# A graph row kept in one step, and ScalarE's keys and scores ahead of its exponentials

**Profile.** One profiled execution on the slowest core, in us unless ns is written; L12 is line 12 of the kernel. 1 busy time (PEld: TensorE's weight loads), 2 busy tenths in 40 slices (PEclk: granted clock), 3 DMA queues, 4 the chain that ended last, 5 costly groups with the idle time before them and its releaser, 6 DMA issues.

```text
span 4837.0 us, 54373 instructions
## 1 busy us (share of the span) xinstructions
PE 2818.0 (58%) x14056; PEld 2106.1 (44%) x14056; DVE 3424.0 (71%) x12471; ACT 1864.3 (39%) x4101; POOL 3210.0 (66%) x3340
## 2 busy tenths in 40 slices
PE   5444555555656755675566645674567556754667
PEld 4333444444445533454345524452345334543445
DVE  5677766665565777777777767786777777776774
ACT  3333343444444532353234423452245323442344
POOL 0765665544534677777777777777777777777774
PEclk9656777777778867897679967896689767986789
DMA  3443343333322333333333333333333333333332
GB/s 79 111 115 104 106 110 94 94 90 92 94 66 78 95 102 106 106 105 107 106 105 106 108 105 105 106 106 106 106 106 106 107 106 106 105 107 109 108 109 70
DMA packets 173873, 490.01 MB, mean 101 GB/s; under 512 B 55117, under 2 KB 62923, under 8 KB 170219
## 3 DMA queue, kind: packets, MB, share of 16 engines
q0 software_dynamic: 159744, 436.42, 31.5%
q1 hardware_dynamic: 13802, 49.92, 4.1%
HBM read 484.42 MB, written 1.70 MB: 101 GB/s over the span
## 4 chain that ended last, share of the span: by engine, by line
POOL 41%; issue 17%; PE 17%; DVE 14%; ACT 7%; DMA 3%; SPq 0%; POOLq 0%; DVEq 0%; ACTq 0%
POOL gath L419 41%; PE psO L556 5%; PE psS L578 5%; DVE psV L1096 4%; PE psO L495 3%; DMA gath<-in_kv_table,rowi 2%; DVE srow L916 2%; DVE rneg L1129 2%; ACT srow L692 1%; PE psT L537 1%; ACT short L790 1%; PE psT L481 1%; ACT srow L687 1%; DVE srow L925 1%; DMA srow<-in_adj 1%
## 5 line engine op out<-in xcount | busy, mean ns | idle before, releaser
L419 POOL DMA_INDIRECT gath<-in_kv_table,rowi x3328 | 3208.4, 964 | 1578.7 <-issue 994.9
L1096 DVE SCALAR_TENSOR_TENSOR psV<-gath,wmix,psV 128x256 f32<-128x256 f32 x2912 | 1397.9, 480 | 511.0 <-DMA gath<-in_kv_table,rowi 487.8
L556 PE MATMUL psO<-vals,prT 128*128 128x128 f32 x5616 | 988.4, 336 | 1298.4 <-ACT prT L641 1298.3
L556 PEld LDWEIGHTS psO<-vals,prT 128*128 128x128 f32 x5616 | 900.0, 245 | 1363.7 <-ACT prT L641 1274.7
L578 PE MATMUL psS<-keys,qT 128*128 128x512 f32 (+3 forms) x1568 | 859.3, 700 | 259.9 <-ACT keys L641 259.9
L641 ACT ACTIVATE prT<-psT 128x512 f32<-128x512 f32 (+3 forms) x979 | 510.8, 545 | 605.1 <-PE psT L537 468.4
L578 PEld LDWEIGHTS psS<-keys,qT 128*128 128x128 f32 x1568 | 316.7, 230 | 720.7 <-issue 264.5
L641 ACT ACTIVATE srow<-psS 128x512 f32<-128x512 f32 (+2 forms) x628 | 342.3, 553 | 432.2 <-PE psS L578 364.9
L726 ACT ACTIVATE fexp<-fin,fneg 128x16 f32<-128x16 f32 x208 | 64.0, 307 | 1070.1 <-DVE fneg L997 1070.0
L537 PE MATMUL psT<-ident,srow 128*128 128x128 f32 x2256 | 378.5, 302 | 0.0
L1129 DVE TENSOR_REDUCE rneg<-srow 128x1 f32<-128x3072 f32 (+25 forms) x162 | 324.7, 2005 | 50.6 <-ACT srow L641 50.6
(11 more groups left out here) (147 smaller groups left out, 4116.9 us busy)
## 6 DMA issues: line engine op xcount, KB each, us to landing
gath<-in_kv_table,rowi POOLq DMA_INDIRECT x3328, 2.8
srow<-in_adj SPq DMA_DIRECT2D x24, 1455.6 KB, 9.4
srow<-in_adj SPq DMA_DIRECT2D x23, 207.9 KB, 10.7
out_x<-xs SPq DMA_DIRECT2D x25, 64.0 KB
keys<-in_adj SPq DMA_DIRECT2D x1, 1455.6 KB, 14.3
vals<-in_adj SPq DMA_DIRECT2D x1, 1455.6 KB, 19.5
wq_now<-in_Wq SPq DMA_DIRECT2D x8, 64.0 KB, 2.4
wo_now<-in_Wo SPq DMA_DIRECT2D x8, 64.0 KB, 2.2
```

The lines of the kernel that those rows point to most:

```text
L419: pool.indirect_dma_start(gath[:, q, k, :], None, kv_table, bass.IndirectOffsetOnAxis(ap=rowi[:, q, k:k + 1], axis=0))\
L556: one = mm(psO[:, 0:D], prT[:, turn_parity(first, i, c), b * P:(b + 1) * P], vals[:, own(first, i), j, :], start=(j == 0), stop=(j == tile ...
L1096: one = v.scalar_tensor_tensor(dst, gath[:, q, k, :], wmix[:, q, k:k + 1], kv_sum, ALU.mult, ALU.add)
```

**Timings so far.**

- time, median of 3: 4842.3 us
- the profiled execution's own time, and its span: 4838.81 us, 4837.0 us
- busy: VectorE (DVE), GpSimd (POOL), TensorE (PE), ScalarE (ACT): 71%, 66%, 58%, 39%
- 300 to 1500 us, of 1200 us: DVE, PE, POOL, ACT busy: 793.38, 634.15, 628.90, 483.17 us
- 2000 to 2200 us, of 200 us: DVE, POOL, PE, ACT busy: 158.21, 151.27, 143.76, 97.71 us
- the Relu of the last graph row begins: 1462.7 us

**Task.**

```python
# graph layer, h = layernorm(x)
Wh = h @ W
e = Wh @ a[:128] + (Wh @ a[128:]).T
scores = where(adj > 0, leaky_relu(e, 0.2), -9e15)
x = x + elu(softmax(scores, axis=1) @ Wh)
# memory and attention, for each of 8 heads, h = layernorm(x)
sim = q_pk(h) . pk_keys              # 2 x 128 similarities for a token
w, idx = top16 of the sums of the two top16
k, v = softmax(w) @ keys_table[idx], softmax(w) @ values_table[idx]
out = softmax(causal(q(h) @ k.T)) @ v
x = x + concat(out) @ Wo
```

**Modification.** The graph row's order of operations is kept, and its places in the two steps are moved. In the even step the row is masked, its exponentials are taken and it is turned, multiplied and copied out; in the odd step it is added to x; in the next even step it is normalized. On ScalarE, the exponentials of tile i - 1 come behind the keys and scores of tile i in all steps that have a graph row, and the next row's Relu comes behind both in the odd step; the softmax weights of the memory (`weights`) stand inside `row_out` in the even step. On VectorE the reciprocal of tile i - 2 comes first in a step of the two doubled heads, and the row's reciprocal stands behind the search.

```diff
@@ -280,13 +280,16 @@
             r = i // 2 + AHEAD
             return r if first and i % 2 == 0 and r < NT else None
 
-        def row_turned(first, i):
+        def row_ended(first, i):
             r = i // 2 + AHEAD
             return r if first and i % 2 == 1 and r < NT else None
 
-        def row_ended(first, i):
+        def row_normed(first, i):
             r = i // 2 + AHEAD - 1
             return r if first and i % 2 == 0 and r < NT else None
+
+        def rows_turned_before(i):
+            return min(AHEAD + (i + 1) // 2, NT)
 
         def weights_of(first, i):
@@ -301,12 +304,12 @@
             row_turns[r] = turns
             turns += GC
         for i in range(DUO + NT):
-            if row_turned(True, i) is not None:
-                row_turns[row_turned(True, i)] = turns
-                turns += GC
             if i >= 2:
                 tile_turns[i - 2] = turns
                 turns += chunks(True, i - 2)
+            if row_masked(True, i) is not None:
+                row_turns[row_masked(True, i)] = turns
+                turns += GC
 
         def row_turn(r, c):
             return row_turns[r] + c
@@ -489,6 +492,9 @@
                         turn(c + 1)
                     if c == 0 and r >= 1:
                         pe.wait_ge(h_ready, r)
+                    if c == 0 and r > AHEAD:
+
+                        pe.wait_ge(o_ready, 2 * (r - AHEAD) - 1)
                     pe.wait_ge(pT_ready, n + 3)
                     for b in range(min(C, NT - C * c)):
                         j = C * c + b
@@ -547,9 +553,9 @@
                     for c in range(n):
                         if c + 1 < n:
                             turn(i, c + 1)
-                        if c == 0 and row_turned(first, i + 2) is not None:
-
-                            pe.wait_ge(h_ready, row_turned(first, i + 2) + 1)
+                        if c == 0 and first and i < DUO - 2:
+
+                            pe.wait_ge(h_ready, rows_turned_before(i + 2))
                         pe.wait_ge(pT_ready, tile_turn(h, first, i, c) + 3)
                         for b in range(min(C, tile(first, i) + 1 - c * C)):
                             j = C * c + b
@@ -599,7 +605,7 @@
                     find_sims(tile(first, i + 3), weights, sims_bank(first, i))
 
                 for i, there in steps_of(first, last):
-                    r, e, w = row_turned(first, i), row_ended(first, i), weights_of(first, i)
+                    m, e, w = row_masked(first, i), row_normed(first, i), weights_of(first, i)
                     if there(-3):
                         project(i - 3)
                     if there(3):
@@ -609,13 +615,13 @@
                             pe.wait_ge(wq_loaded[own(first, i)], 16 if duo(first, i) else head_of(h, first, i) * 16)
                         mm(ps_q, wq_now[:, own(first, i), :], xT[:, tile(first, i) * P:(tile(first, i) + 1) * P],
                            start=True, stop=True).then_inc(q_ps, 1)
-                    if r is not None:
-                        graph_row(r)
                     if there(-2):
                         attend(i - 2)
                     if e is not None:
                         pe.wait_ge(q_ready, i + 1)
                         turn_norm2(e)
+                    if m is not None:
+                        graph_row(m)
                     if there(0):
                         score(i, there(3))
                     if there(-2):
@@ -693,8 +699,10 @@
                                      bias=gneg[:, r % 2:r % 2 + 1], accum_out=gsum[:, r % 2:r % 2 + 1])\
                     .then_inc(g_exp, 1)
 
-            def row_out(r):
+            def row_out(r, between=None):
                 for c in range(GC):
+                    if between and c == GC - 2:
+                        between()
                     n = row_turn(r, c)
                     w = min(C, NT - C * c) * P
                     act.wait_ge(pv_done, n + 1)
@@ -749,6 +757,7 @@
             norm2_out(1)
             act.wait_ge(top_done, 1)
             early_sims(2)
+            deviations(3, slice(2, 3))
 
             def section(h, first, last):
                 base, cbase = base_of(h, first), chunk_base(h, first)
@@ -757,7 +766,7 @@
                     held(act, "act")
                 for i, there in steps_of(first, last):
                     q = i % 2
-                    m, r, e, w = (row_masked(first, i), row_turned(first, i), row_ended(first, i),
+                    m, r, e, w = (row_masked(first, i), row_ended(first, i), row_normed(first, i),
                                   weights_of(first, i))
 
                     def values():
@@ -767,20 +776,16 @@
                     late = not first and i == 1
                     if there(-1) and not late:
                         values()
-                    if e is not None:
-                        deviations(e + 1, slice(e, e + 1))
+                    if r is not None:
+                        deviations(r + 1, slice(r, r + 1))
                     if there(3):
                         act.wait_ge(top_done, base + (i + 2))
                         sims_out(base + (i + 3), 1 - q, sims_bank(first, i))
                     if there(0):
                         act.wait_ge(q_ps, base + (i + 1))
                         nc.scalar.activation(qT[:, :], ps_q, ACT.Copy, scale=SCALE).then_inc(q_ready, 1)
-                    if there(2):
+                    if there(2) and m is None:
                         weights(base + (i + 2), q)
-                    if r is not None:
-                        row_out(r)
-                        if r + 1 < NT:
-                            row_relu(r + 1)
 
                     def exponentials():
 
@@ -792,7 +797,7 @@
                             .then_inc(p_ready, 1)
 
-                    early = not duo(first, i) and there(-2) and there(-1) and chunks(first, i - 2) >= LONG
+                    early = m is None and r is None and there(-2) and there(-1) and chunks(first, i - 2) >= LONG
                     if there(-2):
                         for c in range(chunks(first, i - 2)):
                             n = tile_turn(h, first, i - 2, c)
@@ -804,10 +809,6 @@
                             copy(prT[:, k, 0:width], psT[k][:, 0:width]).then_inc(pT_ready, 1)
                             if early and c == LONG - 1:
                                 exponentials()
-                    if e is not None:
-                        norm2_out(e)
-                    if m is not None:
-                        row_weights(m)
                     if there(-2):
                         act.wait_ge(rrec_ready, base + (i - 1))
                         act.wait_ge(pv_done, tile_turn(h, first, i - 2, chunks(first, i - 2) - 1) + 3)
@@ -815,7 +816,12 @@
                             .then_inc(o_ready, 1)
                     if late:
                         values()
-                    if there(-1) and not early:
+                    if e is not None:
+                        norm2_out(e)
+                    if m is not None:
+                        row_weights(m)
+                        row_out(m, lambda: weights(base + (i + 2), q))
+                    if there(-1) and not early and m is None and r is None:
                         exponentials()
                     if there(0):
                         t = tile(first, i)
@@ -827,6 +833,10 @@
                             act.wait_ge(s_ps, cbase + (g + 1))
                             copy(scores_of(first, i)[:, c * CH:c * CH + width], score_bank(first, i, c)[:, 0:width])\
                                 .then_inc(s_ready, 1)
+                    if there(-1) and (m is not None or r is not None):
+                        exponentials()
+                    if r is not None and r + 1 < NT:
+                        row_relu(r + 1)
                     if there(-2):
                         act.wait_ge(ot_ps, base + (i - 1))
                         if w is not None:
@@ -1067,6 +1077,7 @@
             row_end(1)
             weigh2(weigh1(0, 0), 0)
             row_norm(1)
+            row_end(2)
             restart()
 
             def section(h, first, last):
@@ -1075,7 +1086,7 @@
                 for i, there in steps_of(first, last):
                     q = i % 2
                     done = [0]
-                    m, r, e = row_masked(first, i), row_turned(first, i), row_ended(first, i)
+                    m, r, e = row_masked(first, i), row_ended(first, i), row_normed(first, i)
 
                     def mix(k):
                         if not there(0):
@@ -1100,17 +1111,19 @@
                         else:
                             one.then_inc(kv_ready, 1)
 
-                    if e is not None:
-                        row_end(e)
-                    if m is not None:
-                        row_mask1(m)
+                    def tile_denominator():
+                        if there(-2):
+                            dve.wait_ge(p_ready, base + (i - 1))
```

(18 more changed lines are left out.)

**Forecast.** It took VectorE to set each round's pace: 20.6 us of waits removed less 15.9 us added gains 4.7 us a round, 108 us over 23 rounds, less some 15 us, giving 4750 us, range 4670 to 4825.

**Effect.** New time over old: 0.967, so faster.

The changed kernel takes 4682.98 us (4682.32 to 4684.16, 4 runs) against 4843.1 us beside it: a ratio of 0.967, 95% interval 0.965 to 0.969, 160 us less.

A forecast was written before the change was run, and what follows sets the result against it.

The forecast's parts named there:

- The four waits that go: VectorE's waits for adjacency row, rstd, hexp and row exponentials in the graph-row stage: 391.7 us over 19 rounds, 20.6 a round, vanish.
- The wait that comes: At each step's head, twice a round, VectorE stands still for keys, scores and exponentials: 5.9 + 9.0 = 14.9 us a round.
- 1 us for the Relu: The next Relu, behind the exponentials, should hold VectorE's second mask pass another 1 us a round, an estimate.
- keys and scores of the odd step: Part of the head wait, read from the old trace mid-stage, 953.1 to 960.3 us: 7.2 us.
- The 15 us taken off for late rounds: Some 15 us deducted for late rounds, with more banks, where the row's turns on TensorE and ScalarE end after VectorE.
- Nothing changes after the stage: Claim that the time behind the stage of the graph rows stays as it was, with no gain or loss.
- Adding the waits up: VectorE's four waits in the stage, 143.5, 103.1, 89.5 and 55.6 us, were summed to 391.7 us as removable.
- The way to the other side: Masks, row exponentials, turns, scores and tile exponentials in series in the even step: 8 us more a round, about 4920 us; slower 0.14.

**Why the prediction was right in direction and too small.**

The change took 160 us off, 4843.1 to 4682.98 us. The main cause is that VectorE waits less in the stage of the graph rows: in 22 rounds of two tiles and one row its work is the same 898 us before and after, its waits fell from 443.5 to 316.1 us, and the rounds became shorter by just that, 1355 to 1227 us. It got there by where the row's parts now stand, not by ScalarE's new order of scores and exponentials: with that order alone put back, the changed kernel was 103 us faster.

- **The four waits that go.** It said that VectorE's waits for the adjacency row, rstd (one over the row's deviation), hexp (the exponential of the row's output) and the row's exponentials, 20.6 us a round, all disappear. They did: 439.0 us in 22 rounds, 20.0 us each, and none of the four is left.
- **The wait that comes.** It priced the new wait at the head of each step by keys, scores and exponentials, 14.9 us a round, and 1 us for the Relu, 15.9 us together. Measured: 301.1 / 22 = 13.7 us and 14.7 / 22 = 0.7 us, together 14.4 us. So a round gained 5.8 us and not 4.7 us. The mechanism held, and one term was too dear: keys and scores of the odd step, read as 7.2 us from a step in the middle of the old trace, took 4.1 us in the step that answers to it, as in the even step. Left out was the time from VectorE's last write to the keys, 0.9 and 0.3 us, so the two head waits of that round came to 13.0 us. In the old trace the eight score matmuls of that odd step took 6.43 us, at a granted clock of 0.57 over the stretch, behind 4.91 us in which TensorE waited for the keys; after the change they took 3.37 us at 1.00, the higher level (2.4 GHz), behind a wait of 0.37 us. What raised the clock there was not tested. The 1 us for the Relu was taken from no row; it measured 0.7 us.
- **The 15 us taken off for late rounds**, in which the row's turns would end after VectorE, named something real, but not a loss of late rounds, and no row gave its size. In all 22 even steps ScalarE began the keys straight behind the row, 0.7 to 2.6 us after VectorE's last write (1.7 us on the mean); where it waited for TensorE alone, in odd steps, this took 0.3 to 0.5 us. That is some 28 us over the whole stage (an estimate: 22 times 1.7 - 0.4 us), and it is a part of the 301.1 us of head waits, not a cost beside them. The late rounds gained most, 7.6 us each in the last twelve and 3.7 us in the first ten, since 92 of the 103 us of waiting for rstd stood there.
- **"Nothing changes after the stage"** was wrong. The diff also lets the exponentials run early in the doubled heads' steps without a row. The six steps behind the last row became 19.9 us shorter, four of them from about 24 to 20 us; with that condition alone put back the kernel took 4700.35 us, 17.4 us more. This line of the diff was not read as a change of its own.
- **Adding the waits up** gave a good sum and would have given a bad cause. The largest of the four, 164.5 us for the adjacency row, was worth 9 us by itself: with the loads cut to 128 of 3327 columns the old kernel took 4833.1 us, and the wait for rstd, which VectorE meets right behind it, grew by 160.3 us. With rstd alone made ahead of ScalarE's keys and scores the old kernel took 4731.6 us, 110 us less; with both 4645.5 us, 196 us less. The sum was near the truth because the change takes all four away at once, so that none can grow in the place of another. The prediction did not ask whether the four waits hide one another; had only some of them gone, the same adding would have failed, as the 9 us show.
- **Why rstd was late:** it depends on one row's variance, which in a middle step of the kernel before was there at 909.59 us; ScalarE began rstd at 923.61 us, 14.0 us later, behind all that its program had ahead of it. The adjacency row was there at 918.1 us, inside that time; with its load cut, the same step had the variance at 905.3 us and ScalarE at 919.27 us, 14.0 us again. The Trainium skill states on the page "PSUM — Partial Sum Buffer", section "Engine vs sequencer instructions", that ScalarE's queue is a strict FIFO. This trace agrees: work of 0.5 us stood 14.0 us behind earlier work.
- **The way to the other side**, a series of masks, row, scores and exponentials that costs more than the waits it replaces, did not come about, but its root was real. Its price of 4920 us leaves out the 15 us taken off: 8 us more in each of 23 rounds than in the forecast of 4750 us is 4934 us. With the exponentials ahead of the keys and scores again, the changed kernel took 4580.15 us: 103 us less. With VectorE's reciprocal behind the search in the odd steps, it took 4536.66 us: 146 us less. The prediction took both places as given by the change; each is a cost inside a change that gained in sum.
- **The sum of the misses.** The forecast was 108 us for the rounds less 15 us, 93 us in all; measured were 160 us. The rounds and the last step with a part of a row gave 141 us, the steps behind them 20 us, and 6 us were lost elsewhere: 155 us by the profiled spans.

No run splits the gain of the rounds between the parts of the row that moved. The two edits that made the changed kernel faster, exponentials first and the late reciprocal, were not tried together.

**What to carry to other kernels.**

Cut the traces to the same number of rounds and compare busy time and waits of the engine that sets the pace: if its work is equal, the change is the difference of its waits, and the new ones can be priced from the old trace, if the stretch that is read ran at the clock that the new order will have (here 7.2 us of the old trace became 4.1 us). The wait with the most time need not be worth anything: look at the next wait of that engine and ask whether its releaser would have been earlier. When a change moves several things, try each of its orders by itself, as a gain in sum can hide costs of the same size.

**What was not expected of the hardware.**

GpSimd's gathers kept nearly their price while the rest grew denser: in the stretch of 22 rounds it was busy 726.71 us for 711 instructions before and 732.77 us for 708 with the reciprocal late in the odd steps, 1% more for each (up to 3% in the other runs), though that stretch is 1078 us long and not 1355 us and moved 121 and not 98 GB/s. VectorE did the same work in both, 898 and 896 us. So the stage before was slow by the order of its instructions; what would limit it below 1078 us, no run shows.
